# Routed expert tiles: rows turned two tiles ahead, scatters written out, and the output bias added before the sends

**Trace summary.** One profiled execution on the slowest core, in us unless ns is written; L12 is line 12 of the kernel. 1 busy time (PEld: TensorE's weight loads), 2 busy tenths in 40 slices (PEclk: granted clock), 3 DMA queues, 4 the chain that ended last, 5 costly groups with the idle time before them and its releaser, 6 DMA issues.

```text
span 627.3 us, 13919 instructions
## 1 busy us (share of the span) xinstructions
PE 471.6 (75%) x3871; PEld 374.7 (60%) x3872; DVE 406.9 (65%) x1376; ACT 330.2 (53%) x1131; POOL 174.2 (28%) x254
## 2 busy tenths in 40 slices
PE   0376998797977954148888888874657755999997
PEld 0144665464744643148777777761157754999996
DVE  3744777867879765736777777766837535655652
ACT  0363986865958551845555555542364223444542
POOL 1100000532505326725665666660033000000000
PEclk9988998887989876559999999995569556999999
DMA  7893010211201001212222222215300000001001
GB/s 217 292 337 117 34 52 18 69 49 54 64 21 35 19 18 38 85 41 64 67 67 67 67 67 67 68 47 167 100 2 2 0 0 2 18 18 33 17 17 34
DMA packets 38918, 40.05 MB, mean 64 GB/s; under 512 B 5728, under 2 KB 31456, under 8 KB 38752
## 3 DMA queue, kind: packets, MB, share of 16 engines
q1 hardware_dynamic: 34528, 30.61, 16.2%
q0 software_dynamic: 4352, 8.99, 4.1%
HBM read 27.98 MB, written 11.61 MB: 63 GB/s over the span
## 4 chain that ended last, share of the span: by engine, by line
PE 37%; DVE 6%; issue 5%; ACT 5%; POOL 2%; DMA 2%; ACTq 1%; DVEq 0%; SPq 0%; POOLq 0%
PE lower L510 13%; PE lower L629 5%; PE upper L645 5%; ACT xtT L819 3%; PE upper L654 3%; PE lower L618 3%; PE lower L592 2%; PE lower L563 2%; PE lower L310 1%; POOL sent_rows L982 1%; PE upper L577 1%; PE lower L637 1%; PE upper L578 1%; ACT sig L824 1%; DVE pick L1480 1%
## 5 line engine op out<-in xcount | busy, mean ns | idle before, releaser
L510 PE MATMUL lower<-xtT,P 128*128 128x128 f32 x576 | 85.3, 292 | 16.9 <-DVE gl L1427 9.5
L711 ACT ACTIVATE P<-lower,nm 128x128 f32<-128x128 f32 x256 | 91.3, 422 | 5.0 <-DVE nm L1130 5.0
L510 PEld LDWEIGHTS lower<-xtT,P 128*128 128x128 f32 x576 | 71.7, 196 | 30.7 <-ACT xtT L819 19.6
L999 POOL DMA_INDIRECT done_rows<-yt,row_to x72 | 71.2, 989 | 34.9 <-issue 33.1
L711 ACT ACTIVATION_READ_ACCUMULATOR P<-lower,nm 128x1 f32 x256 | 67.2, 263 | 0.0
L824 ACT ACTIVATE sig<-lower 128x256 f32<-128x256 f32 x72 | 27.6, 383 | 65.9 <-PE lower L510 64.1
L1425 DVE TENSOR_TENSOR gl<-sig,lower 128x256 f32<-128x256 f32 x72 | 30.4, 422 | 41.8 <-ACT sig L824 38.4
L1130 DVE TENSOR_REDUCE nm<-lower 128x8 f32<-128x1024 f32 x32 | 39.0, 1222 | 17.2 <-PE lower L364 17.2
L834 ACT ACTIVATE P<-W12T 128x512 f32 x72 | 45.4, 632 | 0.0
L391 PE MATMUL upper<-PT,V 128*32 128x128 f32 x512 | 23.2, 305 | 29.4 <-DVE PT L1154 29.4
L517 PE MATMUL upper<-W3T,gl 128*128 x288 | 44.5, 277 | 1.0 <-DVE gl L1427 1.0
(11 more groups left out here) (256 smaller groups left out, 1120.8 us busy)
## 6 DMA issues: line engine op xcount, KB each, us to landing
xt<-sent_rows SPq DMA_DIRECT2D x72, 65.0 KB, 1.8
ctx<-in_ctx SPq DMA_DIRECT2D x1, 4096.0 KB, 20.4
Kq<-done_rows SPq DMA_DIRECT2D x8, 512.0 KB, 4.0
ctxT<-in_ctxT SPq DMA_DIRECT2D x4, 512.0 KB, 5.6
mask_rows<-in_mask_rows SPq DMA_DIRECT2D x8, 256.0 KB, 2.7
V<-in_ctxT SPq DMA_DIRECT2D x4, 512.0 KB
W12T<-in_W12T SPq DMA_DIRECT2D x1, 2048.0 KB, 10.0
out<-xs SPq DMA_DIRECT2D x8, 256.0 KB, 2.3
```

Of the source, the lines that this page charges most:

```text
L510: last = mm(pb[2 + at % 2][:, c, :], W_now[:, at % 2, c, :], xtT[:, at % 2, :], start=True, stop=True)
L711: last = do(P[:, b % 2, h, :], pb[2 * (b % 2) + h // 4][:, h % 4, :], ACT.Exp, bias=nm[:, b % 2, h:h + 1], accum_out=sums[:, b, h:h + 1])
L999: pool.indirect_dma_start(done_rows, bass.IndirectOffsetOnAxis(ap=row_to[:, at:at + 1], axis=0), yt[:, at % RING, :], None).then_inc(Z[f"y ...
```

**Starting point.**

| | us |
|---|---|
| median of 3 runs | 628.23 |
| the profiled execution | 629.09 (span 627.3) |
| busy PE / DVE / ACT / POOL over the span | 471.6 / 406.9 / 330.2 / 174.2 |
| stretch 340 to 380 (tile loop): PE / PEld / DVE / ACT / POOL busy of 40.00 | 34.94 / 30.95 / 28.71 / 22.44 / 23.63 |
| granted TensorE clock in that stretch | 1.00 |
| L999 POOL scatter x72: busy, mean of one | 71.2, 0.989 |
| DVE xs L1349 (residual add of a group) waited for PE upper L399 | 8.5 in 8 waits |
| POOL xs L960 (bias add) x8, one | 1.278 |

**Reference program.**

```python
x = x + cross_attention(ctx, layernorm(x))      # 8 heads; ends in "... W_out) + b_out"

x = x + ffn(layernorm(x)):                      # top 2 of 8 experts for every token
    top_v, top_i = top_k(x @ Wg.T, 2); probs = softmax(top_v)
    for e in range(8):
        h1, h2 = x @ W1[e].T, x @ W2[e].T       # 128 -> 256
        y = (h1 * sigmoid(h1) * h2) @ W3[e].T   # 256 -> 128
        out += y * (weight of e for this token)

x = x + depool(layernorm(x), ctx)               # third block
x = x + expert_choice_ffn(x)                    # fourth block
```

**Change tried.** TensorE turns tile i + 2 in step i instead of tile i + 1, and the first two tiles ahead of the loop. ScalarE copies turned tile i + 2 in step i, to the xtT buffer that hidden i has just read. GpSimd's loop of 9 rounds of 8 scatters becomes 72 written-out scatters, and the small add `hold_back` in front of each goes. The sends keep theirs. The bias add of group g stands in front of the send of group g - 3 and waits for the second score matmul of group g, where before it stood behind that send.

```diff
@@ TensorE, tile_step
-                if not isinstance(i, int) or i + 1 < TILES:
-                    turn_tile(i + 1, (at + 1) % RING)
+                if not isinstance(i, int) or i + 2 < TILES:
+                    turn_tile(i + 2, (at + 2) % RING)
...
-            turn_tile(0, 0)
+            turn_tile(0, 0); turn_tile(1, 1)
@@ ScalarE, tile_step
                 sigmoid(i, at)
-                if not isinstance(i, int) or i + 1 < TILES:
-                    tile_T(i + 1, at + 1)
                 if not isinstance(i, int) or i + 2 < TILES:
+                    tile_T(i + 2, at)
                     weights(i + 2, at, e)
...
-            tile_T(0, 0)
+            tile_T(0, 0); tile_T(1, 1)
@@ GpSimd
-            bias(0); bias(1); bias(2)
-            for p in range(NG):
+            bias(0)
+            for g in range(1, NG):
+                pool.wait_ge(Z["S_ps"], GB * g + 2)
+                bias(g)
+                if g >= 3:
+                    send(g - 3, (g - 3) % 2)
+            for p in range(NG - 3, NG):
                 send(p, p % 2)
-                if p + 3 < NG:
-                    bias(p + 3)
...
             def scatter(i, at):
                 pool.wait_ge(Z["yt_done"], i + 1)
-                hold_back(NG + i)
                 pool.indirect_dma_start(done_rows, ...)
...
-            with pool.Fori(0, TILES, BODY) as i:
-                for at in range(BODY):
-                    scatter(i + at, at)
+            for i in range(TILES):
+                scatter(i, i % BODY)
```

**After the run.** Faster: a run takes 4.3% less time than it did.

The changed kernel takes 600.79 us (median of 4, 600.47 to 602.22) against 628.05 us before (627.34 to 628.67) in the same comparison: ratio 0.9571, interval 0.9552 to 0.9589. That is 27 us, three times the 8.7 us that were forecast. In the two profiled executions the span fell by 28.7 us (627.3 to 598.6), and the time is gone from two stretches: the first hidden group of the tile loop starts at 262.74 us instead of 276.49 us, 13.75 us earlier, and from there to the fetch of the finished rows (394.78 against 423.62 us) it takes 132.04 us instead of 147.13 us, 15.09 us less. What follows is as long as before, 203.8 and 203.7 us.

What follows compares the result with a forecast made beforehand. TensorE was taken to bound the tile loop, its load stream plus the wait for turned rows making the period. 628.2 - 9.3 (inner tiles) - 0.7 (last scatter) + 0.3 (two turns) = 618.5; 1 us taken back: 619.5 us, range 615.5 to 625.

Steps and rivals of the forecast that it cites:

- the last scatter's 0.7 us: After the last tile, the scatter starts 1.26 us after yt is ready; about 0.7 us of that should go.
- the bias adds: Ahead of the tile loop: moving them, 1.28 us each, changes the time within 0.5 us, counted as 0.
- The second turn ahead of the loop: At the tile loop's start: opening with two turns costs some 0.3 us.
- TensorE's wait for the turned rows: End of each tile: 0.28 us idle until ScalarE writes xtT, 17.0 us in 58 tiles; turning two ahead removes it.
- 0.15 us a tile for 62 inner tiles: Tile loop: gain per inner tile, for a period near 1.65 us instead of 1.80; 9.3 us in all.
- the end of the outward loads: Within a tile: outward loads ended at 344.16, before the 0.28 us idle; matmuls behind loads run somewhat longer.
- sigmoid, gating and outward chain: Within a tile: this chain leaves little more than 0.1 us of slack at a shorter period.
- Edges: Eight loop edges, 11.0 us of idle TensorE loads, stay; 1 us taken back for ScalarE's and VectorE's edges.
- the scatter's small add: GpSimd, before each scatter: 0.18 us plus 0.47 us issue; no limit before, but at 1.64 us a tile one afterwards.
- Slower through the clock: Tile loop: pauseless TensorE gets the lower clock, 16 tiles cost 15 us, ending near 634 us; chance of slower 0.06.

**Why the prediction was wrong.**

The forecast was 619.5 us with a range of 615.5 to 625; 600.79 us were measured. The gain of 27.3 us has two causes of about equal size: the bias add no longer holds up VectorE ahead of the tile loop (13.75 us in the profiled executions, counted as 0), and TensorE no longer waits for turned rows in the loop (15.09 us, the last scatter's 0.7 us included; counted as 8.7). For the loop the direction and the mechanism were right and the size too small; the other half was not seen at all.

**The main cause that was missed.** The forecast let the bias adds move by a few microseconds, in a stage where the residual add waits for TensorE's projection and not for them, and counted 0 for it. That looked only at who waits for the add's result. The add cost the time that it took from VectorE: while a GpSimd add of 1.28 us ran directly behind a send, a VectorE instruction of 0.15 to 0.2 us on small SBUF tiles (once a run of three) stayed for 1.9 to 2.3 us until the add was over (197.27 to 199.29 beside the add of 197.94 to 199.23), once in each of five attention groups. TensorE waits for VectorE there: its longest such wait in one group was 4.0 us and is now 2.2. With the bias add's place changed alone the kernel took 615.46 us against 629.41 (ratio 0.9775). With the adds left behind the sends in GpSimd's order, but four of the five held until VectorE reads row maxima from PSUM, it took 618.98 us, with the one long instruction left in front of the fifth. With an add on a spare tile put back into the changed kernel, just behind each send, it took 614.69 us, and all five long instructions were back. The trace of the kernel before already holds the 2.02 us, but no list of waits shows it: a stalled instruction counts as busy.

The Trainium skill has this rule in "SBUF — State Buffer", section "Who interferes with whom": GpSimd's only SBUF port pair is the second pair of VectorE, and a VectorE instruction with two SBUF inputs, or in a 2-port mode, and a GpSimd instruction that reads SBUF shut each other out for a whole instruction, while `tensor_reduce` never contends. The traces agree: the instruction that stayed 2.02 us has two SBUF inputs, and the row maximum beside an add keeps its 1.22 us. Two of the long ones read a single tensor, one on 128x4 (1.89 us) and one on the mask, 128x512, beside the very first bias add (1.49 instead of 0.42 us); whether they ran in a 2-port mode, the traces don't say. By the page, whoever issues first gets the pair; here the VectorE instruction was held some 0.7 us before the add's own record began, while the last indirect DMA ran. Whether the add had taken the port by then, no run here settles, and the runs show the time and place of the stall, not the port itself.

**The clock.** Part of the loss was at TensorE. In the last attention group of the kernel before, the granted clock fell to 0.50 (1.2 GHz), behind a lull: TensorE busy 1.67 us of 4.00 between 222 and 226 us and 2.56 of 4.00 in the next. With the bias add moved it stayed at 1.00 (2.4 GHz), and the group took 21.4 instead of 28.0 us. The kernel in which only that group kept its stall took 24.5 us for it, at a mean of 0.93; the kernels with all five stalls took 28.0 us, at 0.77. So 3.1 us come with that group's own stall, a short fall of the clock included, and 3.5 us with the longer time at the lower clock. Two earlier groups too were at 0.87 before and at 0.93 after, and gained 2.6 and 3.0 us where two groups with 0.93 in both kernels gained 1.6 and 2.0. The clock also moves without a stall: in the attention group ahead of these five it was 0.93 before and 1.00 after, worth 1.5 us, while with the bias add's place changed alone that group was as before (23.7 us at 0.93). In a sentence of the Trainium skill ("TensorE: Matmul & The Clock Gate", section "What's actually happening") "the default state is throttled, and activity releases the throttle"; the trace agrees that the fall comes behind a lull, but a lull like it (1.71 us of 4.00, then 2.09 and 2.63) left the clock at 1.00 in the changed kernel.

**What was given back.** From the last residual add to the first hidden group it is 38.9 us after the change and was 35.5 us before, so that 17.1 us won in the attention became 13.75 us at the loop's start. The last three sends set this stretch: GpSimd starts on them at 220.94 us instead of 235.07, 14.1 us earlier, and what the attention won behind that point doesn't help. From there to the first turned tile it takes 39.8 us (before: 40.3). The second turn ahead of the loop then costs 0.9 us: from the first turn to the first hidden group it is 2.03 instead of 1.15 us. The forecast had 0.3 us for it. The first four steps of the loop, 9.34 us instead of 10.25, win as much again.

**The tile loop, right in kind, too small in size.** The forecast put TensorE's wait for the turned rows at the end of every tile and expected it to go: it went, from 17.0 us in 58 waits to none on the list. It counted 0.15 us a tile for 62 inner tiles, 9.3 us, with a period of 1.65 us. The term was mis-sized: inner tiles now step by 1.55 us on average (286.16 to 296.98 for seven steps) against 1.81, and the 59 inner steps behind the first four take 90.9 us instead of 106.9, 15.9 us less. The count had taken the end of the outward loads, 1.53 us into a tile, and added to it for the matmuls behind; in fact the next tile's loads start 0.09 us before that end, so that a tile without a wait takes 1.45 us. In steps of 1.62 us the outward loads come 0.17 us later, 0.13 us behind the second gl product: there the sigmoid, gating and outward chain binds, for which the forecast had left 0.1 us of slack. Edges were held to be fixed, with 1 us taken back; one is 3.26 us now against 2.92, and the eight together took 2.4 us more. With the rows turned ahead alone the kernel took 617.09 us (ratio 0.9791), and its loop was 13.2 us shorter than that of the kernel before.

**GpSimd's part.** It was said that the scatter's small add did not bind before, and would at the new period. The first half holds: with the scatters written out and the small add gone, and nothing else changed, the time stayed (ratio 1.0004). The second does not: with the rows ahead and the small add kept, tiles kept the same steps of 1.45 and 1.62 us, as GpSimd needed only 1.45 us from one scatter to the next and not the 1.64 that had been added up. The loop took 1.9 us more than without the add. Of these, 0.7 us is the last scatter, as forecast (0.57 against 1.27 us behind yt); the rest lies at the loop edges, some 0.15 us at each, and its cause stays open.

**Slower through the clock.** The rival, a TensorE without pauses that is granted the lower clock for part of the loop, did not come: the mean granted clock was 1.00 between 280 and 384 us.

**What to carry to other kernels.**

A GpSimd instruction off the critical path can still cost its whole length and more on VectorE (1.8 us for an add of 1.28): look for instructions of VectorE that take many times their usual duration beside a GpSimd one, as no list of waits shows them. Place GpSimd's elementwise work beside VectorE instructions that read PSUM (here a row maximum, 1.22 us with and without the add), with a semaphore that says when, rather than where GpSimd happens to be free. In a software pipeline, take the new period from where loads can start again, not from where the last ones end, and ask what each engine's chain costs at the loop edges.

**What the runs showed that was not expected.**

- A VectorE instruction of 0.19 us stayed for 2.02 us beside a GpSimd add of 1.29 us: it was held some 0.7 us before the add began by the profile, behind an indirect DMA. Sends without an add behind them held nothing.
- Five stalls of about 1.8 us each, 9 us in sum, were worth 14.1 us of the kernel's time, as a lower granted clock came on top, 3.5 us of it in the last group.
- TensorE's fp32 weight loads follow one another more closely than their recorded durations say: 1.45 us for a tile whose three runs of loads sum to 0.97 + 0.14 + 0.53 = 1.64 us.
